# Row tiles in two transfers instead of three, for a graph layer on eight cores

## The diff under test

A row tile of 8,192 columns comes as two transfers of 4,096 columns (16 KiB for each partition) instead of three of 2,736, 2,736 and 2,720 (10.7 KiB). The ring has two slots of 16 KiB for each partition instead of three of 10.7 KiB; each of the two wide slots takes four slots of `at` instead of three. The end of the last tile comes in four pieces of 1,024 columns instead of 1,024, 1,024 and 672.

```diff
-THIRDS = (2736, 2736, 2720)
-THIRD_FIRST = (0, 2736, 5472)
-END_WIDTHS = (512, 512, 336)
-PIECE = THIRDS[0] // 2
-ROW_SLOTS = 6
+SPANS = (4096, 4096)
+SPAN_FIRST = (0, 4096)
+END_WIDTHS = (512, 512, 512, 512)
+PIECE = SPANS[0] // 2
+ROW_SLOTS = 4
...
-    _widths = [_w // 2 for _w in THIRDS for _ in range(2)]
+    _widths = [_w // 2 for _w in SPANS for _ in range(2)]
     if _n == OTHERS - 1:
-        _widths[4:] = [_w for _w in END_WIDTHS for _ in range(2)]
+        _widths[2:] = [_w for _w in END_WIDTHS for _ in range(2)]
...
 WIDE_FROM = LOADS_OF[42][0] // 2
 WIDE_SLOTS = 2
+WIDE = 4
...
-                first = min(range(AT_SLOTS - 2), key=lambda s: max(last[held[b]] for b in range(s, s + 3)))
-                wide.append([(s, None, held[s]) for s in range(first, first + 3)])
-                held.update({s: len(last) - 1 for s in range(first, first + 3)})
+                first = min(range(AT_SLOTS - WIDE + 1), key=lambda s: max(last[held[b]] for b in range(s, s + WIDE)))
+                wide.append([(s, None, held[s]) for s in range(first, first + WIDE)])
+                held.update({s: len(last) - 1 for s in range(first, first + WIDE)})
...
-    rows = nc.dram_tensor("rows", [OTHERS, len(THIRDS), T, 2 * PIECE], F32, kind="ExternalInput").ap()
+    rows = nc.dram_tensor("rows", [OTHERS, len(SPANS), T, 2 * PIECE], F32, kind="ExternalInput").ap()
...
-            return at[:, first:first + 3, :].rearrange("p s c -> p (s c)")
+            return at[:, first:first + WIDE, :].rearrange("p s c -> p (s c)")
```

More of the change, by code:

```diff
@@ L474, in load_rows @@
                     wait_for_slot(sp, END_SLOT[i])
-                    source = rows[n, len(THIRDS) - 1, :, first - THIRD_FIRST[-1]:first - THIRD_FIRST[-1] + 2 * width]
+                    source = rows[n, len(SPANS) - 1, :, first - SPAN_FIRST[-1]:first - SPAN_FIRST[-1] + 2 * width]
                     sp.dma_start(slot(END_SLOT[i])[:, 0:2 * width], source).then_inc(end_loaded[i], 16)
@@ L484, in load_rows @@
                         wait_for_slot(sp, at_slot)
-                third = max(i for i, at_column in enumerate(THIRD_FIRST) if at_column <= first)
-                source = rows[n, third, :, first - THIRD_FIRST[third]:first - THIRD_FIRST[third] + 2 * width]
+                span = max(i for i, at_column in enumerate(SPAN_FIRST) if at_column <= first)
+                source = rows[n, span, :, first - SPAN_FIRST[span]:first - SPAN_FIRST[span] + 2 * width]
                 sp.dma_start(row_slot(q)[:, 0:2 * width], source).then_inc(row_loaded[s], 16)
@@ L901 @@
         by_row = np.concatenate([adj[own0 + OWN:], adj[:own0]]).reshape(OTHERS, T, N)
-        rows = np.zeros((OTHERS, len(THIRDS), T, 2 * PIECE), np.float32)
-        for third, (first, width) in enumerate(zip(THIRD_FIRST, THIRDS)):
-            rows[:, third, :, :width] = by_row[:, :, first:first + width]
+        rows = np.zeros((OTHERS, len(SPANS), T, 2 * PIECE), np.float32)
+        for span, (first, width) in enumerate(zip(SPAN_FIRST, SPANS)):
+            rows[:, span, :, :width] = by_row[:, :, first:first + width]
         x_tiles = np.concatenate([x[own0 + OWN:], x[:own0]]).reshape(OTHERS, T, FD)
```

## The computation

```python
h = jnp.maximum(_layernorm(x, axis=-1), 0.0)      # x: 8192 x 256
deg = adj.sum(axis=1)                              # adj: 8192 x 8192
dis = (deg + 1e-8) ** (-0.5)
a_norm = dis[:, None] * adj * dis[None, :]
x = x + (a_norm @ h) @ W.T + b
```

## Where the time went without the edit

| | before |
|---|---|
| time, median of 3 runs | 696.38 us (695.66 to 696.53) |
| span of the profiled execution, slowest core (3) | 695.0 us |
| spans of the other working cores (1, 5, 7) | 693.6, 694.8, 693.6 us |
| TensorE busy | 524.4 us, 75% |
| VectorE busy | 359.1 us, 52% |
| ScalarE busy | 241.5 us, 35% |
| GpSimd busy | 392.3 us, 56% |
| moved by DMA | 282.10 MB, mean 406 GB/s |
| row transfers | 135 into `row_sb`, 8 into `at`, 3 small ones at the end |

### One profiled run, no edit

One profiled execution on the slowest core, in us unless ns is written; L12 is line 12 of the kernel. 1 busy time (PEld: TensorE's weight loads), 2 busy tenths in 40 slices (PEclk: granted clock), 3 DMA queues, 4 the chain that ended last, 5 costly groups with the idle time before them and its releaser, 6 DMA issues.

```text
span 695.0 us, 6454 instructions; the slowest of 8 cores (666.4 to 695.0 us)
## 1 busy us (share of the span) xinstructions
PE 524.4 (75%) x1280; PEld 259.6 (37%) x1280; DVE 359.1 (52%) x548; ACT 241.5 (35%) x370; POOL 392.3 (56%) x386
## 2 busy tenths in 40 slices
PE   0758549555535587975787765999699999999997
PEld 0423223222212233322333222344235546566786
DVE  4745554433543274543533753755377555554643
ACT  2434343222223253333332333332233334444540
POOL 2633633779998944456667686539877663100014
PEclk9978888886767898999868897899989999999999
DMA  7999999999999999999999999999999999999993
GB/s 298 427 421 427 422 426 422 423 419 423 419 421 418 422 372 410 425 422 419 425 422 425 421 414 415 366 405 420 422 405 406 419 418 405 379 429 420 424 413 147
DMA packets 41223, 282.10 MB, mean 406 GB/s; under 512 B 4576, under 2 KB 4704, under 8 KB 18912
## 3 DMA queue, kind: packets, MB, share of 16 engines
q1 hardware_dynamic: 38304, 276.45, 96.1%
q10 hardware_dynamic: 2880, 5.24, 2.0%
HBM read 279.58 MB, written 2.10 MB: 405 GB/s over the span
## 4 chain that ended last, share of the span: by engine, by line
DMA 57%; PE 17%; DVE 12%; POOL 8%; issue 4%; ACT 1%; SPq 1%; DVEq 0%; POOLq 0%; ACTq 0%
DMA row_sb<-rows 49%; PE acc L548 11%; DMA at<-turned 7%; POOL at_sum L807 7%; DVE sums L686 7%; PE acc L590 3%; DVE parts L753 3%; PE acc L578 2%; ACT row_sb L622 1%; DVE at L796 1%; ACT hd_own L652 0%; POOL dis_own L834 0%; DVE blocks L743 0%; DVE folded L747 0%; PE acc L572 0%
## 5 line engine op out<-in xcount | busy, mean ns | idle before, releaser
L548 PE MATMUL acc<-at,xs 128*128 128x512 f32 (+1 forms) x752 | 362.4, 642 | 147.8 <-ACT xs L628 147.8
L807 POOL TENSOR_TENSOR at_sum<-at_sum,at 128x512 f32<-128x512 f32 (+1 forms) x282 | 324.6, 1151 | 135.0 <-DMA at<-turned 103.4
L686 DVE TENSOR_REDUCE sums<-row_sb 128x1 f32<-128x1368 f32 (+1 forms) x135 | 212.4, 1574 | 273.0 <-DMA row_sb<-rows 272.9
L548 PEld LDWEIGHTS acc<-at,xs 128*128 128x128 f32 x752 | 159.6, 216 | 346.1 <-issue 343.4
L622 ACT ACTIVATE row_sb<-row_sb 128x1368 f32<-128x1368 f32 (+1 forms) x135 | 180.7, 1338 | 281.6 <-DMA row_sb<-rows 281.2
L548 PE MATMUL acc<-at,hd_own 128*128 128x512 f32 (+1 forms) x280 | 106.4, 532 | 1.8 <-ACT hd_own L652 1.8
L817 POOL TENSOR_TENSOR dis<-dis,mhalf 128x1 f32<-128x1 f32 x48 | 26.5, 551 | 104.7 <-DVE dis L691 104.7
L548 PEld LDWEIGHTS acc<-at,hd_own 128*128 128x128 f32 x280 | 53.0, 190 | 54.3 <-issue 52.4
L628 ACT ACTIVATE xs<-xs,dis 128x256 f32<-128x256 f32 x44 | 22.4, 508 | 109.8 <-POOL dis L817 109.8
L711 DVE TENSOR_SCALAR xs<-xs,mv,rstd 128x256 f32<-128x256 f32 x48 | 33.4, 702 | 1.0 <-POOL rstd L823 1.0
L823 POOL TENSOR_TENSOR rstd<-vare,mhalf 128x2 f32<-128x2 f32 x24 | 17.0, 709 | 22.8 <-DVE vare L706 21.8
(11 more groups left out here) (45 smaller groups left out, 144.7 us busy)
## 6 DMA issues: line engine op xcount, KB each, us to landing
row_sb<-rows SPq DMA_DIRECT2D x90, 1368.0 KB, 11.8
row_sb<-rows SPq DMA_DIRECT2D x45, 1360.0 KB, 12.3
at<-turned SPq DMA_DIRECT2D x64, 512.0 KB, 14.0
at<-turned SPq DMA_DIRECT2D x31, 1024.0 KB, 12.8
at<-rows SPq DMA_DIRECT2D x6, 1368.0 KB, 14.8
xs<-x_others ACTq DMA_DIRECT2D x20, 256.0 KB, 8.0
at<-rows SPq DMA_DIRECT2D x2, 1360.0 KB, 14.7
hd_own<-x_own SPq DMA_DIRECT2D x4, 512.0 KB, 12.7
```

The source lines that it names most:

```text
L548: last = pe.matmul(acc[h][a][:, at_column:at_column + T * CHUNKS[c][5]], scaled[:, h * T:(h + 1) * T], chunk_tile(c, j), start=(k == FIRST ...
L686: nc.vector.tensor_reduce(row_sum(q), row_piece(q), AX_X, ALU.add).then_inc(dve_summed, 1)
L807: nc.gpsimd.tensor_tensor(columns, columns, chunk_tile(c, j), ALU.add).then_inc(chunk_added, 1)
```

## Expected

The prediction took the DMA engines to bound the kernel and summed 696.4 us, minus 3 for fewer packets, minus 1.6 for order, plus 9 for queue drains, to about 700.5 us; predicted 700 us, range 690 to 709.

## On the chip

Change in run time: +4.7%.

| | before | after |
|---|---|---|
| time, median | 696.45 us (4 runs) | 730.01 us (727.45 to 731.61, 4 runs) |
| ratio to before | | 1.0473, 95% interval 1.0447 to 1.0499 |
| span of the profiled execution, slowest core | 695.0 us (core 3) | 729.3 us (core 1) |

What follows compares the result with a forecast made beforehand.

Steps and rivals of the forecast that it cites:

- The DMA engines bound the kernel where the change acts: Row stream: DMA share 9 in nearly every slice; from 60 to 160 us, 1.01 at 424 and 421 GB/s.
- The work left in the queue after an issue falls from 6.2 to 3.7 us: Row ring: longer sums and transfers leave less queued work, so the queue drains when VectorE turns to column sums.
- the term of the sum that was mis-sized: Added idle time: 8 us at five column sums before the last chunk, 1 us for layer-norm bursts; 9 us in all.
- The reordering counts only for SyncE's list, as 1.6 us gained: Ahead of the last chunk stand half of tile 38's rows instead of two thirds: 0.7 MB, 1.6 us less.
- A third fewer packets saves 3.5 us: Row transfers: 6,100 fewer packets at about 9 ns over 16 engines, 3.5 us, 3 us of it before the last chunk.
- The end moves with the last chunk's landing, and TensorE's tail keeps its length: Kernel's end: TensorE works without a gap from 569.74 us, so the end follows the chunk of 546.23 us.

Runs made afterwards that it cites:

- the run that differs from it only behind that point: Changed kernel with the second and fourth part's column sums moved behind the next row sum (TURN_LAG 0.4 and 0.7): 722.15 us, ratio 1.0348.

## Looking back

### Why the prediction was wrong

The main cause of the slowdown is that the DMA engines, which bound the kernel, ran out of queued transfers: their idle time rose from 12 to 40 us, 28 of the 34 us. Two things that came with the half tiles did it together, a ring of only two slots and a new order of VectorE's work.

The ring: with two slots of 16 KiB too little row data stays queued while a slot is held by the sums. Row sums cut to half their length took the changed kernel from 730.0 to 718.8 us and left the kernel before at 696.6 us. Two slots instead of three in the kernel before, with its transfers of 10.7 KiB for each partition and its order, took 764.9 us (one run). Up to tile 28 of the 48 row tiles, where no column sums have changed place, the changed kernel had lost 12.5 us (9.5 in the run that differs from it only behind that point), and with half sums 1.2.

The order: sorted anew against half tiles, VectorE's column sums of four of the six parts moved ahead of a row sum. With those of the second and fourth part moved ahead of a row sum in the kernel before, it took 706.7 us, 10 more; with the same two moved behind one in the changed kernel, it took 722.2 us, 8 less.

Those two shares make some 18 to 22 of the 34 us. The rest, 12 to 16 us, was lost between tiles 28 and 40, where the third, fifth and sixth part's column sums stand early and the ring is short at once; no run separates the two there. The same 32 KiB of ring cut into four slots of 8 KiB took 702.6 us, but it undoes both: more slots, and a row sum ahead of the column sums again.

Point by point:

- **The DMA engines bound the kernel where the change acts.** Right: the time came as idle time of these engines.
- **The work left in the queue after an issue falls from 6.2 to 3.7 us.** The mechanism was right, and its price was the term of the sum that was mis-sized. I put it at 9 us: up to 2.5 us at each of five column sums, and 1 us for bursts of layer-norm work. New idle time of the DMA engines was 28 us. Up to tile 15, ahead of all column sums, the row stream already lost 6 us: at 30 us layer-norm work held VectorE for 1.5 us after rows had landed, the slot was held 3.85 us, and the DMA share was 0.52 from 32 to 36 us. I took the mean of the queued work and not its low points. At the second part's column sums the rate fell to 82 GB/s for 9 us.
- **The reordering counts only for SyncE's list, as 1.6 us gained.** This step failed. I followed the last chunk past the row transfers and did not ask where VectorE's column sums came to stand. VectorE waited 28.8 us there for GpSimd's additions instead of 9.0: it came to them before the part's last chunk had been added, with the next row sum standing behind them. At two of the parts alone this costs 10 us, with three slots too.
- **A third fewer packets saves 3.5 us.** It did not appear in the total: the queue of the rows and chunks was busy 672 us against 668. In the packets' records the median time of a 16 KiB packet is 611 ns and of one of 10,944 bytes 411 ns, 0.7% less per byte, which would be 3.3 us over the 201 MB of rows. But the mean is 633 ns against 419, as more packets take far longer than the median. Over all of them that excess is 17 us of sixteen engines' time for the 16 KiB packets, against 6 for those of 10,944 bytes before. It goes with the short ring and not with the packet's size: with two slots instead of three in the kernel before, packets of the same 10,944 bytes have the same median and a mean of 445 ns. Some of the long ones are the first after a gap: in the changed kernel the 16 that start from 34.7 to 35.8 us, after the issue at 33.89, take 0.9 to 1.8 us each. Why they are slow was not tested.
- **The end moves with the last chunk's landing, and TensorE's tail keeps its length.** This failed as well. I also took the wrong chunk: the one issued at 546.23 us, which the chain of waits of the kernel before leads to, is the fifth part's last (step 37.2). The sixth part's (step 38.6) was issued at 570.48 us:

```profile
546.23 0.33 SPq L498 DMA_DIRECT2D at<-turned  x1
...
570.48 0.33 SPq L498 DMA_DIRECT2D at<-turned  x1
```

So four column sums stand ahead of it and not five, and a third of a tile's rows (1.4 MB, 3.3 us at 424 GB/s) moved behind it, not a sixth (0.7 MB, 1.6 us). Neither is what decided the time. In the changed kernel rows fell so far behind that TensorE waited for the scaled tile 43 until 672.9 us; the tail without a gap shrank from 125 to 56 us, and the end followed the row stream: tile 47's degree came 34.2 us later and the kernel ended 34.3 us later.

That a DMA engine does nothing about a slot that is not free is seen in the changed kernel at 33.89 us: SyncE issues the next rows right after VectorE's sum, and the DMA share, 0.17 in the 0.9 us before, is 0.82 in the 1.1 us behind. The Trainium skill, "DMA: Bandwidth & Descriptors", section "Anatomy of one DMA — SWDGE (gpsimd) path", says the same of a DMA issued from GpSimd: "any semaphore wait happens on the issuing sequencer before dispatch". By that rule only transfers issued before SyncE's wait can keep the engines busy during it, and this trace, of transfers issued from SyncE, agrees.

What of the ring's share is the length of a hold and what is the release of rows in half tiles only was not separated further. A changed kernel with a third slot of 16 KiB, its space taken from the chunks' slots (32 instead of 36), has no time: with 32 the engines, which take their lists strictly in order, end up waiting for each other. Smaller gaps have other ends, such as the one from 409 to 414 us in the changed kernel (share 0.35), where SyncE stood 10 us at a chunk slot that TensorE had not yet freed, with a row transfer behind it in its list. It lies ahead of tile 28, so part of the 12.5 us is this.

### What to carry to other kernels

For a stream that bounds a kernel, size the ring by what is still queued when a slot comes free: the data of a ring period, less the hold (the reading engine's other work included), less one transfer, less the fixed latency. Fewer and larger slots of the same total shrink it from both sides (a longer hold and a longer transfer). Look at its low points and not its mean. When a tile is cut differently, go through every list that is sorted by position and ask which long piece of work has changed places with a release.

### What the runs showed of the hardware

With row transfers of 1,024 KB in a ring of four slots (runs of 8 KiB) the stream of rows and chunks moved 419 GB/s from 17 to 240 us. With 1,368 KB in three slots it moved 423, with 2,048 KB in two slots 409, and with 1,368 KB in two slots 387. The Trainium skill, "DMA: Bandwidth & Descriptors", section "Bandwidth", tells to batch to 1 MiB or more and gives 341 GB/s at 1 MB and 425 at 16 MB for a transfer by itself, issued from GpSimd. No run here issues from GpSimd; in this stream, issued from SyncE, a slot more or less was worth 36 GB/s at the same transfer size (423 against 387), and doubling the size from 1,024 to 2,048 KB in the same 32 KiB of ring lost 10.
